# One-pass projections from split operands in a graph block kernel, with the second batch's high part rounded on VectorE

## The chip, the cores and the metric

The kernel runs on one core of one Trainium2 chip. The metric is the device time of one execution in microseconds: the median of the runs shown, each the time of one launch of the whole program. All compute is in one kernel; inputs and the output lie in device memory.

## The reference, cut to what matters

Two batches. `xyz` (here `ctx_4096`) is 512 features by 512 points, `points` (`x`) 256 channels by 512 points, `w` two 256 x 256 matrices. The same `w` serves as centre and neighbour weight, so a block is one projection and one sum over the point and its eight nearest:

```python
sq = jnp.sum(xyz * xyz, axis=1)
d2 = sq[:, :, None] + sq[:, None, :] - 2.0 * jnp.einsum('bdn,bdm->bnm', xyz, xyz)
_, idx = jax.lax.top_k(-d2, k)
...
for i in range(NUM_BLOCKS):
    shortcut = points
    p = _lrelu(points)
    g = _group_point(p, idx_t)
    c = jnp.einsum('oi,bin->bon', w_center[i], p)
    gn = jnp.einsum('oi,bikn->bokn', w_neighbor[i], g)
    points = (c + gn.sum(axis=2)) / (K + 1.0) + shortcut
```

k is 8, the slope of the leaky ReLU 0.01, and a block beyond the second takes the second matrix. Four blocks run twice over (two layers with the same neighbours), so there are eight steps, each over both batches, all in float32.

## The kernel before, in words

Everything lives in SBUF and PSUM between the loads and the stores. Tiles have 128 partitions. Each engine has its own in-order program; semaphores join them. An order written out by hand sets what each engine does when; no planner is involved.

The head finds the neighbours. SyncE loads `xyz` in four tiles per batch, then `x`, then `w`. ScalarE squares tiles (L164), VectorE sums them (L230) and splits the sum into a high part, cast on ScalarE (L169), and the rest (L233). TensorE computes the Gram matrix in float32 (`gram`, L321) and the norms with one-pass matmuls (`norms`, L334 and L339). `norms(0)` stands ahead of the Gram matmuls of tile t = 2. ScalarE adds the norms up (`pair_norms`, L178), VectorE forms the keys (`key_row`, L251), TensorE transposes the upper triangle (L346) and ScalarE copies it back (L187). VectorE's `nearest` takes the eight largest (L261), marks them (L263) and turns marks into a 0/1 mask (L266). TensorE transposes the mask (L353) and adds the identity with one more matmul per row tile (L356); ScalarE copies the result as `near` (L199). TensorE transposes the weights (L419), ScalarE copies them as `wT` (L211).

A step s of batch b is:

- `project` (L360 to 367, TensorE): `p` times `wT` in float32 into two PSUM banks, 8 matmuls of 256 columns per batch. A float32 matmul is two instructions in the trace.
- `split_hi` (L193, ScalarE) and `split_lo` (L274, VectorE): the projection as a high part of type float32r and the remainder. A float32r operand passes TensorE once.
- `mix_tile` (L369 to 379, TensorE): for each half o of the channels, 4 matmuls with `proj_hi` and 4 with `proj_lo` against `near`, 512 columns each.
- `update` (L281, VectorE): mix / 9 plus `points`; `leaky` (L238, VectorE): the next `p`.

```python
with pe.Fori(1, STEPS) as s:
    for b in range(B):
        project(b, s, lambda t: wT[:, slot, t, :])
    for b in range(B):
        for o in range(CT):
            mix_tile(b, s, o)
```

So TensorE projects batch 0, then batch 1, and mixes batch 0, then batch 1; the other engines work on one batch while TensorE works on the other. Each batch has its own banks: 0 to 3 for the mixes, 4 to 7 for the projections. GpSimd only fills constants at the start. Step 0 is written out; its projections and mixes stand between the mask transposes.

## Time and profile before

| what | value |
|---|---|
| median of 3 runs | 148.77 us |
| lowest and highest | 148.16 and 150.9 us |
| span of the profiled execution, first to last instruction | 146.5 us |
| instructions in it | 1747 |
| TensorE, VectorE, ScalarE, GpSimd busy | 141.6, 88.2, 36.4, 1.2 us |

The profile has one execution's own time as its span; a run's time holds in addition what lies around the first and last instruction, so the median stands 2.3 us above the span. In rows, PE is TensorE, PEld its weight load, DVE VectorE, ACT ScalarE, POOL GpSimd, SP SyncE. A group's mean is the length of one instruction's record; records overlap on pipelined engines, so the spacing of starts tells what one costs in a row of them.

### The profile page before, as it was taken

The page shows a single profiled execution, that of the slowest core. Times are in us where ns is not written, and L with a number is a line of the kernel's source. Part 1 is how long each engine was busy: PE and PEld are TensorE (multiplying, and loading weights), DVE is VectorE, ACT ScalarE, POOL GpSimd, SP SyncE. Part 2 cuts the span into 40 slices and gives each one's busy share as a digit, 9 for nine tenths or more (in the row PEclk, how much of TensorE's full clock was granted, in tenths as well). Part 3 has the DMA queues.
Part 4 walks back from the last instruction along what each step waited for, and adds up shares of the span by engine and source line. Part 5 has one row for each costly group of instructions (what it writes and reads, how often), then busy time and mean ns, then how long its engine had stood idle before and what let it go on. Part 6 is the DMA issues. An engine that isn't in the chain of part 4 may idle for free.

```text
span 146.5 us, 1747 instructions
## 1 busy us (share of the span) xinstructions
PE 141.6 (97%) x661; PEld 115.2 (79%) x661; DVE 88.2 (60%) x145; ACT 36.4 (25%) x69; POOL 1.2 (1%) x9
## 2 busy tenths in 40 slices
PE   6999999999999999999999999999999999999991
PEld 1566568888788888888888888888888888888880
...
GB/s 152 339 396 116 0 0 0 4 2 0 0 4 0 0 0 0 0 0 0 0 0 0 0 0 0 0 0 0 0 0 0 0 0 0 0 0 0 0 143 143
DMA packets 2819, 4.76 MB, mean 33 GB/s; under 512 B 256, under 2 KB 768, under 8 KB 2816
## 3 DMA queue, kind: packets, MB, share of 16 engines
...
q8 instruction: 2, 0.03, 0.1%
q14 instruction: 1, 0.01, 0.0%
...
## 4 chain that ended last, share of the span: by engine, by line
PE 92%; DMA 3%; DVE 1%; ACT 1%; SPq 1%; issue 0%
PE bank L376 40%; PE bank L365 38%; PE bank L321 9%; DMA xyz_sb<-in_ctx_dram 3%; PE bank L334 1%; PE bank L353 1%; PE bank L346 1%; SPq L135 1%; PE bank L339 1%; PE bank L419 1%; DVE square_sum L230 0%; DVE square_sum_lo L233 0%; DVE points L281 0%; ACT squares L164 0%; ACT square_sum_hi L169 0%
## 5 line engine op out<-in xcount | busy, mean ns | idle before, releaser
L365 PE MATMUL bank<-wT,p 128*128 (+1 forms) x256 | 56.8, 379 | 0.1
L365 PEld LDWEIGHTS bank<-wT,p 128*128 128x128 f32 x256 | 48.4, 190 | 7.0 <-issue 0.3
L193 ACT CAST proj_hi<-bank 128x512 fp32r<-128x512 f32 x32 | 18.8, 587 | 84.8 <-PE bank L365 84.8
L274 DVE TENSOR_TENSOR proj_lo<-bank,proj_hi 128x512 fp32r<-128x512 f32 x32 | 21.9, 691 | 28.2 <-ACT proj_hi L193 28.2
L376 PE MATMUL bank<-near,proj_hi 128*128 128x512 f32 x128 | 35.8, 402 | 0.0
L376 PE MATMUL bank<-near,proj_lo 128*128 128x512 f32 x128 | 34.2, 389 | 0.0
L281 DVE SCALAR_TENSOR_TENSOR points<-bank,points 128x512 f32<-128x512 f32 x32 | 22.1, 692 | 17.0 <-PE bank L376 17.0
L376 PEld LDWEIGHTS bank<-near,proj_lo 128*128 128x128 f32 x128 | 24.0, 188 | 5.1
L376 PEld LDWEIGHTS bank<-near,proj_hi 128*128 128x128 f32 x128 | 23.9, 188 | 4.7
L238 DVE SCALAR_TENSOR_TENSOR p<-points 128x512 f32<-128x512 f32 x32 | 22.0, 691 | 1.0
L321 PE MATMUL bank<-xyz_sb 128*128 128x512 f32 (+3 forms) x64 | 18.5, 444 | 0.0
L321 PEld LDWEIGHTS bank<-xyz_sb 128*128 128x128 f32 x64 | 11.3, 195 | 6.8 <-issue 3.1
L261 DVE MAX8 top<-keys 128x8 f32<-128x512 f32 x8 | 5.5, 684 | 0.0
L263 DVE MATCH_REPLACE8 marked<-top,keys 128x512 bf16<-128x512 f32 x8 | 5.4, 676 | 0.0
L164 ACT ACTIVATE squares<-xyz_sb 128x512 f32<-128x512 f32 x8 | 4.7, 623 | 2.2 <-DMA xyz_sb<-in_ctx_dram 2.2
L199 ACT CAST near<-bank 128x512 fp32r<-128x512 f32 x8 | 4.2, 602 | 1.2 <-PE bank L353 1.2
L251 DVE SCALAR_TENSOR_TENSOR keys<-bank,norm_pair 128x512 f32<-128x512 f32 (+3 forms) x8 | 3.6, 486 | 1.2 <-PE bank L321 1.2
L230 DVE TENSOR_TENSOR square_sum<-squares 128x512 f32<-128x512 f32 x2 | 1.4, 692 | 4.0 <-ACT squares L164 4.0
L178 ACT ACTIVATE norm_pair<-bank,norm_col 128x512 f32<-128x512 f32 (+3 forms) x8 | 3.6, 528 | 0.9 <-PE bank L339 0.9
L384 PE MATMUL bank<-zeros 128*128 128x512 bf16 x5 | 2.3, 629 | 1.2 <-DVE zeros L285 1.2
L230 DVE TENSOR_TENSOR square_sum<-square_sum,squares 128x512 f32<-128x512 f32 x4 | 2.8, 692 | 0.8 <-ACT squares L164 0.6
L187 ACT COPY keys<-bank 128x128 f32<-128x128 f32 (+2 forms) x6 | 1.8, 380 | 5.1 <-PE bank L346 5.1
...
## 6 DMA issues: line engine op xcount, KB each, us to landing
...
```

What stands on the lines that cost most here:

```text
L164: nc.scalar.activation(squares[b][:, t, :], xyz_sb[b][:, t, :], ACT.Square).then_inc(squared[b], 1)
L193: nc.scalar.copy(proj_hi[b][:, h * HALF:(h + 1) * HALF, :], proj_ps[b][h][:, :].rearrange("q (t c) -> q t c", c=C)).then_inc(hi_ready[b], 1)
L199: nc.scalar.copy(near[b][:, :, rows(r)], maskT_ps[b][r][:, :].rearrange("q (t n) -> q t n", n=P)).then_inc(near_ready[b], 1)
L230: nc.vector.tensor_tensor(square_sum[b][:, t - 1, :], first, squares[b][:, t, :], ALU.add).then_inc(summed[b], 1)
L238: return nc.vector.scalar_tensor_tensor(out=p[b][:, t, :], in0=points[b][:, t, :], scalar=SLOPE, in1=points[b][:, t, :], op0=ALU.mult, op1 ...
L261: nc.vector.max(out=top8[:, b, r, :], in_=keys[b][:, r, :]).then_inc(top8_found, 1)
L263: nc.vector.match_replace(out=marked[:, b, r, :], in_to_replace=top8[:, b, r, :], in_values=keys[b][:, r, :], imm_value=TAKEN).then_inc(to ...
L274: nc.vector.tensor_tensor(proj_lo[b][:, tiles, :], proj_ps[b][h][:, :].rearrange("q (t c) -> q t c", c=C), proj_hi[b][:, tiles, :].bitcast ...
L281: nc.vector.scalar_tensor_tensor(out=points[b][:, t, :], in0=mix_ps[b][t][:, :], scalar=1.0 / (NEIGHBOURS + 1), in1=points[b][:, t, :], op ...
L321: return nc.tensor.matmul(gram_ps[b][r][:, 0:N - r * P], xyz_sb[b][:, t, rows(r)], xyz_sb[b][:, t, r * P:N], start=(t == 0), stop=(t == DT ...
L365: mm = nc.tensor.matmul(to, p[b][:, t, rows(m)], weight(t), start=(t == 0), stop=(t == CT - 1))
L376: mm = nc.tensor.matmul(mix_ps[b][o][:, :], part[:, m, rows(o)], near[b][:, m, :], start=(part is proj_hi[b] and m == 0), stop=(part is pr ...
```

## The change

Step 0 keeps its float32 projection, now of `p_up` and weights that are laid out transposed before the launch. From step 1 on, `p` and the weights (with the 1/9 in them) are each split. `p_hi` is p scaled by 1 - 2^-13 and rounded to float32r, `p_neg_lo` is p_hi - p, and `p_mid` their combination; likewise `w_hi`, `w_neg_lo`, `w_mid`. Three float32r products then stand for W p: main (`p_hi w_hi` plus `p_neg_lo w_neg_lo`, in banks 4 and 5) and mid (`p_mid w_mid`, banks 6 and 7), both shared by the two batches. ScalarE scales main out of its bank (`scale_main`), VectorE subtracts mid (`join`), and the joined projection is split as before, now from SBUF. `points` stay in PSUM banks 0 to 3 from step 1 on: ScalarE seeds them and the mixes accumulate onto them, so `update` is gone from the loop and `p` is made by `slope` on ScalarE and `p_up_tile` on VectorE. Batch 0's `p_hi` is rounded on ScalarE, batch 1's on VectorE; `p_mid` is made on GpSimd.

In the head, the weight transposes, the mask instruction and the identity matmuls go. ScalarE forms `near` from the marks with a Relu, GpSimd adds the identity, ScalarE and GpSimd prepare the weight parts, and `norms(0)` moves from t = 2 to t = 3.

Constants, where tiles now lie, and GpSimd (removed helpers stand in the kernel above; ScalarE's and GpSimd's preparation of the weight parts, six and four instructions of 128x512 ahead of step 0's projection, is left out):

```diff
+UP = 2.0 ** 12
+EPS = 2.0 ** -12
+SHRINK = 1.0 - 2.0 ** -13
...
+        p_slope = [squares[b][:, 0:CT, :] for b in range(B)]
...
+        main_up = [xyz_sb[b][:, 0:DT // 2, :].rearrange("q t (j c) -> q (t j) c", c=C) for b in range(B)]
...
+        points = [[bank[0], bank[1]], [bank[2], bank[3]]]
+        first_proj_ps = [[bank[4], bank[5]], [bank[6], bank[7]]]
+        main_ps = [bank[4], bank[5]]
+        mid_ps = [bank[6], bank[7]]
...
+            def p_mid_tile(b, t, s):
+                pool.wait_ge(p_neg_lo_ready[b], nth(s, t))
+                nc.gpsimd.tensor_tensor(p_mid[b][:, t, :], p_hi[b][:, t, :].bitcast(F32),
+                                        p_neg_lo[b][:, t, :].bitcast(F32), ALU.add).then_inc(p_mid_ready[b], 1)
...
+            with pool.Fori(1, STEPS) as s:
+                for b in range(B):
+                    for t in range(CT):
+                        p_mid_tile(b, t, s)
```

ScalarE:

```diff
+            def seed(b, t):
+                act.wait_ge(points_up_ready[b], t + 1)
+                nc.scalar.mul(points[b][t][:, :], points_up[b][:, t, :], EPS).then_inc(seeded[b], 1)
+            def slope(b, t, s):
+                act.wait_ge(mixed[b], (s - 1) * CT + t + 1)
+                nc.scalar.mul(p_slope[b][:, t, :], points[b][t][:, :], UP * SLOPE).then_inc(slope_ready[b], 1)
+            def p_hi_tile(b, t, s):
+                act.wait_ge(p_up_ready[b], nth(s, t))
+                nc.scalar.mul(p_hi[b][:, t, :], p_up[b][:, t, :], SHRINK / UP).then_inc(p_hi_ready[b], 1)
+            def scale_main(b, h, s):
+                act.wait_ge(main_done[b], nth(s, h))
+                nc.scalar.mul(main_up[b][:, tiles_of(h), :], main_ps[h][:, :].rearrange("q (t c) -> q t c", c=C),
+                              1.0 + EPS).then_inc(main_up_ready[b], 1)
+            def split_hi(b, h, s):
+                act.wait_ge(proj_ready[b], nth(s, h))
+                nc.scalar.copy(proj_hi[b][:, tiles_of(h), :], proj[b][:, tiles_of(h), :]).then_inc(hi_ready[b], 1)
+            def second_half(s):
+                scale_main(0, 0, s)
+                scale_main(0, 1, s)
+                split_hi(0, 0, s)
+                split_hi(0, 1, s)
+                scale_main(1, 0, s)
+                scale_main(1, 1, s)
+                split_hi(1, 0, s)
             square(0)
...
+            act.wait_ge(x_loaded[1], 16)
+            x_up(1)
+            p_hi_tile(0, 0, 1)
+            seed(0, 0)
+            p_hi_tile(0, 1, 1)
+            seed(0, 1)
+            seed(1, 0)
+            seed(1, 1)
+            second_half(1)
+            with act.Fori(2, STEPS) as s:
+                slope(0, 0, s)
+                split_hi(1, 1, s - 1)
+                slope(0, 1, s)
+                p_hi_tile(0, 0, s)
+                p_hi_tile(0, 1, s)
+                slope(1, 0, s)
+                slope(1, 1, s)
```

VectorE:

```diff
+            def first_points(b, t):
+                dve.wait_ge(x_up_ready[b], t + 1)
+                dve.wait_ge(mixed[b], t + 1)
                 nc.vector.scalar_tensor_tensor(
-                    out=points[b][:, t, :], in0=mix_ps[b][t][:, :], scalar=1.0 / (NEIGHBOURS + 1),
-                    in1=points[b][:, t, :], op0=ALU.mult, op1=ALU.add).then_inc(updated[b], 1)
+                    out=points_up[b][:, t, :], in0=points[b][t][:, :], scalar=UP / (NEIGHBOURS + 1),
+                    in1=points_up[b][:, t, :], op0=ALU.mult, op1=ALU.add).then_inc(points_up_ready[b], 1)
+            def second_p_up(b, t):
+                dve.wait_ge(points_up_ready[b], t + 1)
+                nc.vector.scalar_tensor_tensor(
+                    out=p_up[b][:, t, :], in0=points_up[b][:, t, :], scalar=SLOPE, in1=points_up[b][:, t, :],
+                    op0=ALU.mult, op1=ALU.max).then_inc(p_up_ready[b], 1)
+            def p_up_tile(b, t, s):
+                dve.wait_ge(slope_ready[b], nth(s - 1, t))
+                nc.vector.scalar_tensor_tensor(
+                    out=p_up[b][:, t, :], in0=points[b][t][:, :], scalar=UP, in1=p_slope[b][:, t, :],
+                    op0=ALU.mult, op1=ALU.max).then_inc(p_up_ready[b], 1)
+            def p_hi_tile(b, t, s):
+                dve.wait_ge(p_up_ready[b], nth(s, t))
+                nc.vector.tensor_scalar(out=p_hi[b][:, t, :], in0=p_up[b][:, t, :], scalar1=SHRINK / UP, scalar2=None,
+                                        op0=ALU.mult).then_inc(p_hi_ready[b], 1)
+            def p_neg_lo_tile(b, t, s):
+                dve.wait_ge(p_hi_ready[b], nth(s, t))
+                nc.vector.scalar_tensor_tensor(
+                    out=p_neg_lo[b][:, t, :], in0=p_hi[b][:, t, :].bitcast(F32), scalar=UP, in1=p_up[b][:, t, :],
+                    op0=ALU.mult, op1=ALU.subtract).then_inc(p_neg_lo_ready[b], 1)
+            def join(b, h, s):
+                dve.wait_ge(main_up_ready[b], nth(s, h))
+                dve.wait_ge(mid_done[b], nth(s, h))
+                nc.vector.tensor_tensor(proj[b][:, tiles_of(h), :], main_up[b][:, tiles_of(h), :],
+                                        mid_ps[h][:, :].rearrange("q (t c) -> q t c", c=C),
+                                        ALU.subtract).then_inc(proj_ready[b], 1)
...
+            def split_lo(b, h, s):
+                dve.wait_ge(hi_ready[b], 2 * s + h + 1)
+                nc.vector.tensor_tensor(proj_lo[b][:, tiles_of(h), :], proj[b][:, tiles_of(h), :],
+                                        proj_hi[b][:, tiles_of(h), :].bitcast(F32), ALU.subtract).then_inc(lo_ready[b], 1)
+            def projection(s):
+                join(0, 0, s)
+                join(0, 1, s)
+                split_lo(0, 0, s)
+                split_lo(0, 1, s)
+                join(1, 0, s)
+                join(1, 1, s)
...
+            first_split_lo(1)
+            first_points(0, 0)
+            second_p_up(0, 0)
+            first_points(0, 1)
+            second_p_up(0, 1)
+            p_neg_lo_tile(0, 0, 1)
+            p_neg_lo_tile(0, 1, 1)
+            for t in range(CT):
+                first_points(1, t)
+                second_p_up(1, t)
+                p_hi_tile(1, t, 1)
+                p_neg_lo_tile(1, t, 1)
```

TensorE:

```diff
+            def project(b, s, w):
+                for h in range(2):
+                    if b == 1:
+                        pe.wait_ge(main_up_ready[0], nth(s, h))
+                    for t in range(CT):
+                        if h == 0:
+                            pe.wait_ge(p_hi_ready[b], nth(s, t))
+                        for i in range(HALF):
+                            nc.tensor.matmul(main_ps[h][:, i * C:(i + 1) * C], p_hi[b][:, t, rows(h * HALF + i)],
+                                             w_hi[:, w, t, :], start=(t == 0 and i == 0), stop=False, skip_group_check=True)
+                        if h == 0:
+                            pe.wait_ge(p_neg_lo_ready[b], nth(s, t))
+                        for i in range(HALF):
+                            mm = nc.tensor.matmul(main_ps[h][:, i * C:(i + 1) * C], p_neg_lo[b][:, t, rows(h * HALF + i)],
+                                                  w_neg_lo[:, w, t, :], start=False, stop=(t == CT - 1),
+                                                  skip_group_check=True)
+                    mm.then_inc(main_done[b], 1)
+                for h in range(2):
+                    if b == 1:
+                        pe.wait_ge(proj_ready[0], nth(s, h))
+                    for t in range(CT):
+                        if h == 0:
+                            pe.wait_ge(p_mid_ready[b], nth(s, t))
+                        for i in range(HALF):
+                            mm = nc.tensor.matmul(mid_ps[h][:, i * C:(i + 1) * C], p_mid[b][:, t, rows(h * HALF + i)],
+                                                  w_mid[:, w, t, :], start=(t == 0 and i == 0), stop=(t == CT - 1),
+                                                  skip_group_check=True)
+                    mm.then_inc(mid_done[b], 1)
...
+            def mix(b, o, s):
+                for h in range(2):
+                    for part, ready in ((proj_hi[b], hi_ready[b]), (proj_lo[b], lo_ready[b])):
+                        if o == 0:
+                            pe.wait_ge(ready, 2 * s + h + 1)
+                        for i in range(HALF):
+                            m = h * HALF + i
+                            mm = nc.tensor.matmul(points[b][o][:, :], part[:, m, rows(o)], near[b][:, m, :],
+                                                  start=False, stop=(h == 1 and part is proj_lo[b] and i == HALF - 1),
+                                                  skip_group_check=True)
+                mm.then_inc(mixed[b], 1)
...
                 pe.wait_ge(xyz_loaded[0][t], 16)
-                if t == DT // 2:
-                    pe.wait_ge(consts_ready, 5)
+                if t == DT - 1:
+                    pe.wait_ge(consts_ready, 6)
...
-                        mix_tile(b, s, o)
+                first_mix(1, o)
+            pe.wait_ge(w_mid_ready, W_COUNT)
+            for b in range(B):
+                project(b, 1, 1)
+            for b in range(B):
```

Where instructions stand. First VectorE, one turn of the step loop before the change (L281 `update`, L238 `leaky`, L274 `split_lo`; the number at a name is the batch, at a bank its index):

```order
L281 SCALAR_TENSOR_TENSOR points0<-bank0,points0 128x512
L238 SCALAR_TENSOR_TENSOR p0<-points0 128x512
...
L281 SCALAR_TENSOR_TENSOR points0<-bank1,points0 128x512
L238 SCALAR_TENSOR_TENSOR p0<-points0 128x512
L281 SCALAR_TENSOR_TENSOR points1<-bank2,points1 128x512
L238 SCALAR_TENSOR_TENSOR p1<-points1 128x512
...
L274 TENSOR_TENSOR proj_lo0<-bank4,proj_hi0 128x512
...
L274 TENSOR_TENSOR proj_lo0<-bank5,proj_hi0 128x512
L274 TENSOR_TENSOR proj_lo1<-bank6,proj_hi1 128x512
L274 TENSOR_TENSOR proj_lo1<-bank7,proj_hi1 128x512
```

The same turn after it (L430 `split_lo`, L404 `p_up_tile`, L416 `p_neg_lo_tile`, L410 `p_hi_tile`, L424 `join`, whose output lies in the former `xyz_sb`; L404 reads the slope tile in `squares`):

```order
L430 TENSOR_TENSOR proj_lo1<-xyz_sb1,proj_hi1 128x512
...
L404 SCALAR_TENSOR_TENSOR p_up0<-bank0,squares0 128x512
...
L430 TENSOR_TENSOR proj_lo1<-xyz_sb1,proj_hi1 128x512
...
L404 SCALAR_TENSOR_TENSOR p_up0<-bank1,squares0 128x512
L416 SCALAR_TENSOR_TENSOR p_neg_lo0<-p_hi0,p_up0 128x512 x2
L404 SCALAR_TENSOR_TENSOR p_up1<-bank2,squares1 128x512
L410 TENSOR_SCALAR p_hi1<-p_up1 128x512
L416 SCALAR_TENSOR_TENSOR p_neg_lo1<-p_hi1,p_up1 128x512
...
L424 TENSOR_TENSOR xyz_sb0<-xyz_sb0,bank6 128x512
L424 TENSOR_TENSOR xyz_sb0<-xyz_sb0,bank7 128x512
...
L430 TENSOR_TENSOR proj_lo0<-xyz_sb0,proj_hi0 128x512
...
L430 TENSOR_TENSOR proj_lo0<-xyz_sb0,proj_hi0 128x512
```

A turn had 12 instructions and has 18; the high part's remainder of the previous step's batch 1 now stands at its head, between the p of batch 0.

Next ScalarE, the end of step 0 and the first turn of the loop before:

```order
L199 CAST near1<-bank4 128x4x128
L199 CAST near1<-bank5 128x4x128
...
L193 CAST proj_hi0<-bank4 128x512
...
L193 CAST proj_hi0<-bank5 128x512
L193 CAST proj_hi1<-bank6 128x512
L193 CAST proj_hi1<-bank7 128x512
```

And after it, from the end of step 0 into step 1 (L263 `x_up`, L276 `p_hi_tile`, L268 `seed`, L280 `scale_main`):

```order
L253 ACTIVATE near1<-bank5,taken_bias 128x4x128
L263 ACTIVATE points_up1<-x_sb1 128x512 x2
L276 ACTIVATE p_hi0<-p_up0 128x512
L268 ACTIVATE bank0<-points_up0 128x512
L276 ACTIVATE p_hi0<-p_up0 128x512
L268 ACTIVATE bank1<-points_up0 128x512
L268 ACTIVATE bank2<-points_up1 128x512
L268 ACTIVATE bank3<-points_up1 128x512
L280 ACTIVATE xyz_sb0<-bank4 128x512
L280 ACTIVATE xyz_sb0<-bank5 128x512
```

The four seeds stand ahead of the first scale_main of step 1.

Last TensorE, the projections of one turn before, with the first mix behind them:

```order
L365 MATMUL bank4<-wT,p0 128x256
...
L365 MATMUL bank4<-wT,p0 128x256 x3
L365 MATMUL bank5<-wT,p0 128x256 x4
L365 MATMUL bank6<-wT,p1 128x256 x4
L365 MATMUL bank7<-wT,p1 128x256 x4
L376 MATMUL bank0<-near0,proj_hi0 128x512 x4
L376 MATMUL bank0<-near0,proj_lo0 128x512 x4
```

And after:

```order
L543 MATMUL bank4<-w_hi,p_hi0 128x256 x2
L548 MATMUL bank4<-w_neg_lo,p_neg_lo0 128x256 x2
...
L543 MATMUL bank4<-w_hi,p_hi0 128x256 x2
...
L543 MATMUL bank5<-w_hi,p_hi0 128x256 x2
...
L559 MATMUL bank6<-w_mid,p_mid0 128x256 x4
L559 MATMUL bank7<-w_mid,p_mid0 128x256 x4
L543 MATMUL bank4<-w_hi,p_hi1 128x256 x2
L548 MATMUL bank4<-w_neg_lo,p_neg_lo1 128x256 x2
...
L559 MATMUL bank6<-w_mid,p_mid1 128x256 x4
...
L583 MATMUL bank0<-near0,proj_hi0 128x512 x2
L583 MATMUL bank0<-near0,proj_lo0 128x512 x2
```

Banks 4 to 7 served one batch each in pairs; now batch 1's main products go to banks 4 and 5 that batch 0's have filled, and its mid products to banks 6 and 7.

## Rows read from the trace of the kernel before

**Rows 1.** The page: engines (busy us, share, instructions) and the last chain's shares.

```profile
PE 141.6 (97%) x661; PEld 115.2 (79%) x661; DVE 88.2 (60%) x145; ACT 36.4 (25%) x69; POOL 1.2 (1%) x9
...
PE 92%; DMA 3%; DVE 1%; ACT 1%; SPq 1%; issue 0%
```

**Rows 2.** The chain that ended last, in order of time: start us, us, what.

```profile
9.02 1.02 PE bank L334 x8
...
25.57 0.87 PE bank L419 x8
...
30.97 0.06 PE bank L356
...
44.11 6.91 PE bank L365 x32
51.02 7.27 PE bank L376 x32
...
136.06 7.28 PE bank L376 x32
```

**Rows 3.** Busy time by stretch, one projection and one mix stage of the loop.

```profile
44.11:51.02 6.91, 6.91 (x34) 6.08 (x33) 3.46 (x5) 1.76 (x3) 0.00 (x0) 1.00 0.00 0
51.02:58.28 7.26, 7.26 (x33) 6.00 (x33) 4.84 (x7) 0.59 (x1) 0.00 (x0) 1.00 0.00 0
```

**Rows 4.** The page's groups, ScalarE and VectorE: count, busy us, mean ns, idle before.

```profile
L193 ACT CAST proj_hi<-bank 128x512 fp32r<-128x512 f32 x32 | 18.8, 587 | 84.8 <-PE bank L365 84.8
...
L281 DVE SCALAR_TENSOR_TENSOR points<-bank,points 128x512 f32<-128x512 f32 x32 | 22.1, 692 | 17.0 <-PE bank L376 17.0
```

**Rows 5.** Timeline, 9 to 10 us, weight loads: start us, us, engine, line.

```profile
9.21 0.19 PEld L334 LDWEIGHTS bank<-ones,square_sum_hi 128*128 128x128 f32 x1
...
9.76 0.19 PEld L334 LDWEIGHTS bank<-ones,square_sum_lo 128*128 128x128 f32 x1
```

**Rows 6.** Timeline, back-to-back and dependent instructions; a step's end on TensorE and VectorE.

```profile
18.17 1.29 DVE L238 SCALAR_TENSOR_TENSOR p<-points 128x512 f32<-128x512 f32 x2
...
31.43 2.06 ACT L199 CAST near<-bank 128x512 fp32r<-128x512 f32 x4
...
80.12 1.07 PE L376 MATMUL bank<-near,proj_lo 128*128 128x512 f32 x4
...
81.23 0.69 DVE L281 SCALAR_TENSOR_TENSOR points<-bank,points 128x512 f32<-128x512 f32 x1 [0.51 <-PE bank L376]
...
81.95 0.69 DVE L238 SCALAR_TENSOR_TENSOR p<-points 128x512 f32<-128x512 f32 x1
```

**Rows 7.** Groups by form, VectorE's mask instruction.

```profile
L266 DVE TENSOR_SCALAR mask<-marked 128x512 bf16<-128x512 bf16 x8 | 2.4, 294 | 0.3
```

**Rows 8.** Timeline, GpSimd: all that it does is within 0.24 to 2.0 us.

```profile
0.27 0.10 POOL L464 MEMSET const-float32-1.0<- 128x1 f32 x1
...
0.88 0.21 POOL L152 MEMSET ident<- 128x128 f32 x1
...
1.70 0.29 POOL L156 TENSOR_SCALAR_AFFINE_SELECT ident_bf<-ident_bf 128x128 bf16<-128x128 bf16 x1
```

**Rows 9.** Timeline, 3 to 18 us: norms and keys of the first batch.

```profile
3.55 5.11 PE L321 MATMUL bank<-xyz_sb 128*128 128x512 f32 x16
...
8.18 0.69 DVE L233 TENSOR_TENSOR square_sum_lo<-square_sum,square_sum_hi 128x512 fp32r<-128x512 f32 x1 [0.68 <-ACT square_sum_hi L169]
...
10.72 1.78 ACT L178 ACTIVATE norm_pair<-bank,norm_col 128x512 f32<-128x512 f32 x4 [0.43 <-PE bank L339]
...
12.38 0.63 ACT L169 CAST square_sum_hi<-square_sum 128x512 fp32r<-128x512 f32 x1
13.04 0.69 DVE L233 TENSOR_TENSOR square_sum_lo<-square_sum,square_sum_hi 128x512 fp32r<-128x512 f32 x1 [1.52 <-ACT square_sum_hi L169]
...
14.86 1.68 DVE L251 SCALAR_TENSOR_TENSOR keys<-bank,norm_pair 128x512 f32<-128x512 f32 x4
...
17.34 0.82 PE L346 MATMUL bank<-ident,keys 128*128 128x128 f32 x6
```

267 lines of the change are left out of this document (161 added, 106 removed).

## The prediction

> **What bounds the kernel now.** The page comes first: TensorE is busy 97% of a span of 146.5 us, and the chain that ended last runs 92% over it [rows 1]. Next the chain in order of time: from 9.02 us to 143.34 us it stays on TensorE, and the loop shows as seven pairs of pieces, projection (L365) 6.91 us and mix (L376) 7.27 us [rows 2]. A step is thus 14.17 us, and the table of both stretches shows TensorE busy in all of it at a granted clock of 1.00, the upper of its levels, with VectorE busy 8.30 us and ScalarE 2.35 us [rows 3]. The groups say the same from the other side: ScalarE sat idle 84.8 us before L193, always for TensorE [rows 4]. So a step costs what TensorE's instructions cost, until another engine's chain gets longer than them. That is what the change tests: it trades TensorE time for VectorE, ScalarE and GpSimd work.
>
> **Projection matmuls.** Before, 16 float32 matmuls of 256 columns per step are 32 instructions, 6.91 / 32 = 0.216 us each. After, each becomes three one-pass matmuls (L543, L548, L559), 48 instructions of 256 columns. No row has a one-pass matmul of 256 columns. Lower bound: for one-pass matmuls of two columns only the weight load is left, and those loads start at 9.21 and 9.76 us with four between, 0.55 / 5 = 0.110 us each [rows 5]. Upper bound: the mix is one-pass at 512 columns, 7.27 / 32 = 0.227 us; a float32 instruction of 256 columns passes them twice, so a column costs 6.91 us / (32 x 512) = 0.42 ns, and 256 fewer take off 0.108 and leave 0.119 [rows 2]. I take 0.116, nearer the upper end, whose matmuls have columns to pass: 48 x 0.116 = 5.57 us. Mix stays 7.27, the step is 12.84, and seven steps save 7 x (14.17 - 12.84) = 9.3 us.
>
> **What hides the added work.** Per step VectorE gets 18 instructions, ScalarE 14, GpSimd 4. A VectorE instruction of 512 elements takes 0.69 us [rows 4]; the next starts 0.60 after it where it needs nothing from it (two in 1.29 us) and 0.72 after where it does (81.23, 81.95) [rows 6]. Four (p_hi, p_neg_lo of the second batch) wait for the one ahead: 14 x 0.60 + 4 x 0.72 = 11.3 us. p_hi as a float32 tensor_scalar has no row; it lies between 0.29 (the bf16 mask, [rows 7]) and 0.69, and I take 0.69, since all its other float32 neighbours take that. ScalarE: 14 of 0.59 to 0.63 are at most 8.8 us. GpSimd's 128x512 add has no row: its affine_select of 128 elements took 0.29, a memset of one 0.10 and of 128 elements 0.21 [rows 8]. By the memsets 0.10 + 511 x 0.11/127 = 0.54 us, by four affine_selects 1.18 (0.29 each); I take 1.18, the one that reads as well as writes. 4 x 1.18 = 4.7 us. All totals are under 12.84, so cover exists; what counts is order.
>
> The tightest chain closes over the step's end, E, when TensorE has issued the last mix matmul. The result comes 0.20 later (four from 80.12 are issued by 81.03 and VectorE starts at 81.23, [rows 6]), slope on ScalarE 0.59, p_up 0.72, p_hi 0.72, p_neg_lo 0.72: E + 2.95. VectorE's queue is a little later, since it takes tile 0 first: mixed(1,0) at E - 1.82 + 0.20, its slope 0.59, then p_up, p_hi, p_neg_lo, next p_up 0.60 behind, p_hi, and the last p_neg_lo ending at E + 3.2. TensorE fills from E with the first batch's 24 matmuls (2.78) and six of the second: it wants this p_neg_lo at E + 3.48. Slack 0.3 us. VectorE's join of the first batch ends near E + 3.6 and is wanted at 2.78 + 16 x 0.116 = E + 4.6; its proj_lo near E + 4.8, wanted at E + 6.0. p_mid of the second batch's last tile lands near E + 4.3, wanted at E + 4.9. So nothing is late in a steady step.
>
> **The ramp from step 0 to step 1** is not steady. first_points is extra on VectorE, and the seeds stand on ScalarE ahead of scale_main(0,0). With E now the end of the last first_mix: p_neg_lo of batch 0 is done at E - 0.64, then first_points, p_up, p_hi, p_neg_lo of tile 0 and first_points of tile 1 run to E + 2.7, seed(1,1) to 3.4, scale_main to 4.0, and TensorE, which needs that bank from E + 2.78, goes on at 4.1 (a wait that VectorE ended cost it 0.15, 8.87 to 9.02 in [rows 9, 2]). Then p_neg_lo(1,1) is 0.2 late as well. The chain gives 1.3 + 0.2; with p_hi at its lower bound of 0.29 it gives 1.0. I take +1.3; bounds 0 (nothing waits there before the change) and 2.0.
>
> **Before the loop.** The weight transposes go: 0.87 us on the chain; eight identity matmuls go: 8 x 0.056 = 0.45 [rows 2]. Moving norms(0) behind the third tile's gram costs. VectorE's square_sum_lo ended at 8.87 and TensorE had run dry at 8.66; it now does that gram first (2560 columns at L365's 0.216 per 256, 2.16 us), so the norms end near 12.3 instead of 10.6. norm_pair, 1.78 us on ScalarE, then ends near 14.3, the cast at 12.38 moves to 14.2, square_sum_lo at 13.04 to 14.8, and VectorE's in-order first_p and keys with it: keys done near 18.4 instead of 16.54. TensorE waited for those keys at 17.34; it would come at 17.0 and go on at 18.5, +1.2 us [rows 9]. The mask instruction that goes (8 x 0.29, [rows 7]) lets VectorE catch up before marks are wanted; the weight scaling on ScalarE (six of 0.6, spaced 0.48 as in [rows 6]) lies where it would otherwise wait for batch 1's Gram matmuls. GpSimd's add of the identity lies beside projections. Head: -0.87 - 0.45 + 1.2 = -0.1, bounds -1.2 and +1.5. The last copy on ScalarE is 0.59 for 0.69: -0.1.
>
> **Sum.** -9.3 + 1.3 - 0.1 - 0.1 = -8.2 us: the execution of 146.5 us becomes 138.3. The median of the runs, 148.77, stands 2.3 above the profiled span, so 140.6 us.
>
> **Rivals.**
>
> *GpSimd and VectorE exclude each other.* In the trace GpSimd is done by 2.0 us, so no row shows one beside the other [rows 8]. After, each p_mid add starts just when VectorE goes on with p_neg_lo, proj_lo or p_hi, which read twice from SBUF or stream one tensor SBUF to SBUF. Suppose such a VectorE instruction and a GpSimd add can only run one after the other. Three of the four adds (P us each) stand ahead of the last p_neg_lo, and only two p_up instructions, reading PSUM, fit beside them (1.2 us); slack takes 0.3. The step becomes 12.84 + 3P - 1.5: at P = 1.18, 14.88 us, seven steps +5.0, the ramp +1.9 with one add in it, head and end -0.2: 148.8 + 6.7 = 155.5 us, slower. At P = 0.9 it is 14.04 and 149.6. The loop stops gaining from P = 0.94, and the kernel is over 2% slower from P = 1.0. At P = 0.54 it costs 0.1 a step. For it: they meet in every step, since the one that waits for p_neg_lo is GpSimd and the one that goes on is VectorE. Against: a short P, which the memsets would allow. The Trainium skill (SBUF — State Buffer, Who interferes with whom) has this as a rule: a VectorE instruction with two SBUF inputs, or in a two-port mode, and a GpSimd instruction that reads SBUF block each other for the whole instruction; no row of before can confirm it. The same skill (GPSIMD Engine Reference, 3.1) gives 4497 ns for a 2048-element add, by which P would be 1.12, as an estimate, and the time 154.
>
> *The other engines' chain is the bound.* The chain from mixed(1,0) to the last p_neg_lo has seven hops from one instruction to the one that waits for it, which I took at 0.03 to 0.04. The hop into TensorE at 9.02 was 0.15 [rows 9]. If each costs that, 7 x 0.11 = 0.8 less the slack of 0.3 makes the step 13.3: 7 x 0.46 = +3.3 on the forecast, the ramp +0.5 with it, 144.4 us. For it: the slack is thin. Against: the mix group ended at 81.19 and VectorE started at 81.23 [rows 6].
>
> *The weight load does not hide behind 256 columns.* Its record is 0.19 us [rows 5]; 48 x 0.19 = 9.1 us a step, +2.2 x 7 on before: 163 us. Against: the loads of [rows 5] start 0.11 apart though their records are as long.
>
> **How the numbers follow.** Forecast 0.55. Exclusion 0.25: its P lies between 0.54 and 1.18 with most weight high, so 0.15 slower, 0.08 within 2%, 0.02 faster. Chain bound 0.15: 0.10 faster, 0.05 within, should two slips add up. Weight load and the rest 0.05: 0.02 slower, 0.03 within. About 2% is what a measurement of this kernel can tell from no change; the edges are 145.8 and 151.7. Faster 0.67, within 0.16, slower 0.17. Low end: 0.110 per matmul takes off 2.0 and a better ramp or head another 1.2, 137.4. High end: 152.5, which leaves out the worse part of exclusion and the weight load, 0.15 or so; the forecast's own range is 137.4 to 143.
>
> **What would show it.** Right: L543, L548, L559 spaced 0.110 to 0.12 with no idle of TensorE inside a loop step, and a step of 12.6 to 13.1 us; one TensorE wait of 1 to 1.5 us in step 1 for main_up; one near 17 us for keys; wrong head if norms(0) costs nothing. Exclusion: p_neg_lo or p_hi of VectorE longer than 0.69, or starting late exactly at a p_mid's end, and TensorE idle before the second batch's L543. The forecast fails if the step is over 13.6 us.

## The result and the profile after

The changed kernel takes 154.93 us, the median of 4 runs (154.37 to 155.37), where the kernel before, run beside it, takes 149.13 us (148.16 to 150.9): a ratio of 1.0405, with a 95% interval of 1.0355 to 1.0455. It is 4% slower. The forecast was 140.6 us with a range up to 152.5, so both sign and range missed. The time is near that of the first rival, exclusion of GpSimd and VectorE; whether its mechanism is the cause is what the experiments test.

The page of the changed kernel: engines, TensorE's clock by slice, and the last chain's shares.

```profile
PE 137.9 (90%) x757; PEld 113.8 (74%) x757; DVE 121.5 (79%) x179; ACT 82.8 (54%) x151; POOL 46.4 (30%) x50
...
PEclk9999999999999599999999999999999999999999
...
PE 53%; DVE 35%; ACT 7%; issue 3%; DVEq 0%; ACTq 0%
```

In [rows 1] TensorE held 92% of the chain; now it has 53% and VectorE 35%. The same page's groups (count, then busy us and mean ns, then idle time before them and who ended it) say which VectorE instructions grew:

```profile
L183 POOL TENSOR_TENSOR p_mid<-p_hi,p_neg_lo 128x512 fp32r<-128x512 f32 x28 | 36.1, 1289 | 65.5 <-DVE p_neg_lo L416 65.5
...
L543 PE MATMUL bank<-w_hi,p_hi 128*128 128x256 f32 x112 | 23.7, 294 | 8.1 <-DVE p_hi L410 5.9
...
L416 DVE SCALAR_TENSOR_TENSOR p_neg_lo<-p_hi,p_up 128x512 fp32r<-128x512 f32 x28 | 27.2, 971 | 1.2
...
L404 DVE SCALAR_TENSOR_TENSOR p_up<-bank,squares 128x512 f32<-128x512 f32 x24 | 16.5, 686 | 6.0 <-ACT squares L272 6.0
...
L424 DVE TENSOR_TENSOR xyz_sb<-xyz_sb,bank 128x512 f32<-128x512 f32 x28 | 17.9, 680 | 0.9 <-PE bank L559 0.9
...
L410 DVE TENSOR_SCALAR p_hi<-p_up 128x512 fp32r<-128x512 f32 x14 | 13.0, 929 | 0.5
```

The instructions that read PSUM for one input (L404, L424) have the length of [rows 4], 0.69. p_neg_lo (two SBUF inputs) is 0.97 in the mean and p_hi 0.93. The chain in order of time, one step from the end of batch 0's mixes on, as start, length, what (the pieces called issue, 0.02 to 0.04 us between instructions, are left out):

```profile
87.40 0.61 ACT squares L272
88.03 0.70 DVE p_up L404
88.76 0.64 ACT p_hi L276
89.42 1.82 DVE p_neg_lo L416
91.24 0.61 DVE p_up L404
91.88 1.04 DVE p_hi L410
92.94 0.69 DVE p_neg_lo L416
93.64 0.61 DVE p_up L404
94.27 1.01 DVE p_hi L410
95.30 0.70 DVE p_neg_lo L416
96.05 0.51 PE bank L548 x2
...
97.51 0.96 PE bank L559 x8
98.47 3.67 PE bank L583 x16
```

Where [rows 2] showed TensorE pieces alone, the chain now spends 8.65 us of each step on other engines (87.40 to 96.05), nearly all of it in VectorE's queue; TensorE works meanwhile until it runs dry. Three links are long, and GpSimd's timeline has an add at each of them:

```profile
89.40 1.29 POOL L183 TENSOR_TENSOR p_mid<-p_hi,p_neg_lo 128x512 fp32r<-128x512 f32 x1 [6.79 <-DVE p_neg_lo L416]
91.32 1.30 POOL L183 TENSOR_TENSOR p_mid<-p_hi,p_neg_lo 128x512 fp32r<-128x512 f32 x1 [0.63 <-DVE p_neg_lo L416]
93.71 1.27 POOL L183 TENSOR_TENSOR p_mid<-p_hi,p_neg_lo 128x512 fp32r<-128x512 f32 x1 [1.10 <-DVE p_neg_lo L416]
```

The p_neg_lo at 89.42 ends 0.55 us after the add that started 0.02 ahead of it; p_hi at 91.88 and 94.27 (1.03 and 1.00 us on VectorE's timeline) ends 0.29 us after the add beside it. TensorE's timeline shows what that costs:

```profile
95.32 0.50 PE L543 MATMUL bank<-w_hi,p_hi 128*128 128x256 f32 x2 [0.98 <-DVE p_hi L410]
96.05 0.51 PE L548 MATMUL bank<-w_neg_lo,p_neg_lo 128*128 128x256 f32 x2 [0.22 <-DVE p_neg_lo L416]
```

The busy table by stretch, as in [rows 3], for a whole step and for the end of step 1's projection. After the stretch and its length come busy us and count of TensorE, its weight loads, VectorE, ScalarE and GpSimd, then the granted clock of TensorE as a share of 2.4 GHz, DMA share and GB/s:

```profile
68.96:83.71 14.75, 13.55 (x81) 11.87 (x81) 13.39 (x19) 7.97 (x15) 5.16 (x4) 1.00 0.00 1
```

```profile
50.47:54.06 3.59, 3.59 (x18) 3.59 (x19) 2.62 (x5) 2.31 (x4) 1.28 (x1) 0.57 0.00 0
```

A step is 14.75 us where it was 14.17. Added up, before to after: the first mix begins at 35.91 for 36.10 (-0.19); from there to the first loop mix 18.32 us (54.23 - 35.91) for 14.92, +3.40; six further steps 88.49 (142.72 - 54.23) for 85.04, +3.45; the end -0.16. That is +6.5, the spans' 153.0 - 146.5. In the second term, +3.40, stands a wait of TensorE for main_up (`xyz_sb` in the row) in step 1, and behind it, from 50.47 on, a granted clock of 0.57:

```profile
49.13 0.50 PE L543 MATMUL bank<-w_hi,p_hi 128*128 128x256 f32 x2 [2.20 <-ACT xyz_sb L280]
```

### The profile page after: what moved, and what is told of

The parts are those of the page before. It is cut to its first block, busy times and chain, and to the rows that moved or that the text cites. A ratio compares the mean times of both kernels' runs of the same rounds, so it can differ in the third digit from the quotient of the medians.

```text
span 153.0 us, 2160 instructions
## 1 busy us (share of the span) xinstructions
PE 137.9 (90%) x757; PEld 113.8 (74%) x757; DVE 121.5 (79%) x179; ACT 82.8 (54%) x151; POOL 46.4 (30%) x50
## 4 chain that ended last, share of the span: by engine, by line
PE 53%; DVE 35%; ACT 7%; issue 3%; DVEq 0%; ACTq 0%
PE bank L583 19%; DVE p_neg_lo L416 13%; PE bank L492 9%; DVE p_hi L410 9%; DVE p_up L404 8%; PE bank L548 5%; PE bank L529 5%; PE bank L559 5%; ACT p_hi L276 3%; PE bank L571 2%; PE bank L543 2%; ACT squares L272 2%; DVE p_up L397 2%; PE bank L597 2%; DVE points_up L391 1%
## 5 line engine op out<-in xcount | busy, mean ns | idle before, releaser
L183 POOL TENSOR_TENSOR p_mid<-p_hi,p_neg_lo 128x512 fp32r<-128x512 f32 x28 | 36.1, 1289 | 65.5 <-DVE p_neg_lo L416 65.5
L543 PE MATMUL bank<-w_hi,p_hi 128*128 128x256 f32 x112 | 23.7, 294 | 8.1 <-DVE p_hi L410 5.9
L285 ACT CAST proj_hi<-xyz_sb 128x512 fp32r<-128x512 f32 x28 | 17.2, 620 | 23.2 <-DVE xyz_sb L424 23.2
L416 DVE SCALAR_TENSOR_TENSOR p_neg_lo<-p_hi,p_up 128x512 fp32r<-128x512 f32 x28 | 27.2, 971 | 1.2
L543 PEld LDWEIGHTS bank<-w_hi,p_hi 128*128 128x128 f32 x112 | 18.2, 195 | 10.1 <-DVE p_hi L410 7.1
L548 PE MATMUL bank<-w_neg_lo,p_neg_lo 128*128 128x256 f32 x112 | 24.0, 297 | 1.6 <-DVE p_neg_lo L416 1.6
L404 DVE SCALAR_TENSOR_TENSOR p_up<-bank,squares 128x512 f32<-128x512 f32 x24 | 16.5, 686 | 6.0 <-ACT squares L272 6.0
L548 PEld LDWEIGHTS bank<-w_neg_lo,p_neg_lo 128*128 128x128 f32 x112 | 18.0, 198 | 3.0 <-DVE p_neg_lo L416 3.0
L430 DVE TENSOR_TENSOR proj_lo<-xyz_sb,proj_hi 128x512 fp32r<-128x512 f32 x28 | 18.6, 688 | 1.3
L424 DVE TENSOR_TENSOR xyz_sb<-xyz_sb,bank 128x512 f32<-128x512 f32 x28 | 17.9, 680 | 0.9 <-PE bank L559 0.9
L280 ACT ACTIVATE xyz_sb<-bank 128x512 f32<-128x512 f32 x28 | 15.9, 595 | 4.5 <-PE bank L548 4.5
L410 DVE TENSOR_SCALAR p_hi<-p_up 128x512 fp32r<-128x512 f32 x14 | 13.0, 929 | 0.5
L276 ACT ACTIVATE p_hi<-p_up 128x512 fp32r<-128x512 f32 x14 | 8.8, 629 | 1.8 <-DVE p_up L404 1.4
```

Source lines behind the costliest of these rows:

```text
L183: nc.gpsimd.tensor_tensor(p_mid[b][:, t, :], p_hi[b][:, t, :].bitcast(F32), p_neg_lo[b][:, t, :].bitcast(F32), ALU.add).then_inc(p_mid_rea ...
L404: nc.vector.scalar_tensor_tensor(out=p_up[b][:, t, :], in0=points[b][t][:, :], scalar=UP, in1=p_slope[b][:, t, :], op0=ALU.mult, op1=ALU.m ...
L410: nc.vector.tensor_scalar(out=p_hi[b][:, t, :], in0=p_up[b][:, t, :], scalar1=SHRINK / UP, scalar2=None, op0=ALU.mult).then_inc(p_hi_ready ...
L416: nc.vector.scalar_tensor_tensor(out=p_neg_lo[b][:, t, :], in0=p_hi[b][:, t, :].bitcast(F32), scalar=UP, in1=p_up[b][:, t, :], op0=ALU.mul ...
L424: nc.vector.tensor_tensor(proj[b][:, tiles_of(h), :], main_up[b][:, tiles_of(h), :], mid_ps[h][:, :].rearrange("q (t c) -> q t c", c=C), A ...
L430: nc.vector.tensor_tensor(proj_lo[b][:, tiles_of(h), :], proj[b][:, tiles_of(h), :], proj_hi[b][:, tiles_of(h), :].bitcast(F32), ALU.subtr ...
```

## The experiments

Each ratio is against runs of the kernel before on the same chip, whose median was 149.05 us for e1 to e4, 148.92 for e5 to e8, 148.81 for e9 and e10. Where an experiment leaves p_mid stale or zero, its output is not the block's; it is read for time alone. e6 and e9 change the kernel before; all others change the changed kernel. "First mix" is the first mix matmul of step 0, "first loop mix" that of step 1.

**e1_quiet_pool.** GpSimd makes p_mid in step 1 only; later steps take the old one.

```diff
-            with pool.Fori(1, STEPS) as s:
-                for b in range(B):
-                    for t in range(CT):
-                        p_mid_tile(b, t, s)
+            for b in range(B):
+                for t in range(CT):
+                    p_mid_tile(b, t, 1)
...
-                            pe.wait_ge(p_mid_ready[b], nth(s, t))
+                            pe.wait_ge(p_mid_ready[b], nth(1, t))
```

> GpSimd makes p_mid only in step 1; from step 2 on TensorE reads those old tiles (that part of the computation is left out), and all else is unchanged. Exclusion between GpSimd and VectorE: p_neg_lo falls from 0.97 us on average to 0.69, p_hi from 0.93 to about 0.43, TensorE has no wait inside a step, the step is 48 x 0.119 + 7.27 = 12.98 us for 14.75, and six steps take 10.6 us off 154.9: 144.3 us. Rival, VectorE's own queue of 18 instructions and its hops are too long whatever GpSimd does: the step stays above 14.2 us and the time above 151 us.

145.15 us, ratio 0.9741 (0.9714 to 0.9768), 0.85 above the 144.3 expected. Steps of 13.03 us, TensorE busy in all of it. Groups by form of VectorE, 60 to 140 us, and then the timelines of VectorE and TensorE, the last p_neg_lo of a step and the matmuls that want it:

```profile
L415 DVE SCALAR_TENSOR_TENSOR p_neg_lo<-p_hi,p_up 128x512 fp32r<-128x512 f32 x24 | 16.6, 690 | 1.0
...
L409 DVE TENSOR_SCALAR p_hi<-p_up 128x512 fp32r<-128x512 f32 x12 | 5.1, 427 | 0.4
```

```profile
77.26 0.69 DVE L415 SCALAR_TENSOR_TENSOR p_neg_lo<-p_hi,p_up 128x512 fp32r<-128x512 f32 x1
...
78.67 0.40 PE L547 MATMUL bank<-w_neg_lo,p_neg_lo 128*128 128x256 f32 x2
```

Taking GpSimd's adds away, with VectorE's own program untouched, brings p_neg_lo back to 0.69 and p_hi to 0.43. That speaks for exclusion, and against the rival of slow hops between engines, which would have kept TensorE waiting. The rows also give the slack of the closing chain: p_neg_lo ends at 77.95, TensorE comes for it at 78.67, 0.72 us. With the adds the same VectorE path, from p_up of batch 0's second tile to this p_neg_lo, is 7.96 us (88.03 to 95.99) for 5.67 here: the pair of p_neg_lo takes 2.60 for 1.48, the two p_hi 0.60 and 0.57 more, together 2.29. Less the slack that is 1.57, and the step is 1.72 longer.

**e2_half_pool.** From step 2 on the add covers 256 of 512 columns.

```diff
-            def p_mid_tile(b, t, s):
+            def p_mid_tile(b, t, s, n=N):
...
-                nc.gpsimd.tensor_tensor(p_mid[b][:, t, :], p_hi[b][:, t, :].bitcast(F32),
+                nc.gpsimd.tensor_tensor(p_mid[b][:, t, 0:n], p_hi[b][:, t, 0:n].bitcast(F32),
...
+            with pool.Fori(2, STEPS) as s:
                 for b in range(B):
                     for t in range(CT):
-                        p_mid_tile(b, t, s)
+                        p_mid_tile(b, t, s, N // 2)
```

> From step 2 on GpSimd's add covers 256 of the 512 columns (the other half of p_mid keeps step 1's values, so part of the computation is left out). Exclusion for the whole instruction: P falls from 1.29 to about 0.7 us, and the step is 12.98 + 3 x 0.7 - 1.5 = 13.6 us, time 148 us. If a meeting costs a fixed amount whatever the length of the add, the step stays near 14.7 us and the time near 154 us.

144.56 us, ratio 0.971 (0.966 to 0.9759); the step is 13.11, and the expectation missed. The timelines of GpSimd and VectorE:

```profile
85.71 0.74 POOL L183 TENSOR_TENSOR p_mid<-p_hi,p_neg_lo 128x256 fp32r<-128x256 f32 x1 [7.36 <-DVE p_neg_lo L419]
```

```profile
84.94 2.05 DVE L419 SCALAR_TENSOR_TENSOR p_neg_lo<-p_hi,p_up 128x512 fp32r<-128x512 f32 x2
```

The collision is still there: 2.05 us for a pair that e1 has in 1.48 (59.86 us), here with an add of 0.74. The two p_hi grow by 0.04 only (0.47), since the p_up ahead of them, which reads PSUM, covers most of a short add. So the path is 0.65 us longer than in e1, and the slack of 0.72 takes that up: the step is 13.11, beside 13.03. What was wrong in the expectation is the slack of 0.3 us, which had been worked out with p_hi at 0.69. So the price isn't proportional to the adds: most of it comes once the slack is gone.

**e3_pmid_on_dve.** VectorE makes p_mid itself, GpSimd nothing in the loop.

```diff
+            def p_mid_tile(b, t, s):
+                dve.wait_ge(p_neg_lo_ready[b], nth(s, t))
+                nc.vector.tensor_tensor(p_mid[b][:, t, :], p_hi[b][:, t, :].bitcast(F32),
+                                        p_neg_lo[b][:, t, :].bitcast(F32), ALU.add).then_inc(p_mid_ready[b], 1)
...
+                for t in range(CT):
+                    p_mid_tile(0, t, s)
...
+                for t in range(CT):
+                    p_mid_tile(1, t, s)
```

The same stands in step 1, and GpSimd's loop is gone.

> VectorE makes p_mid right behind p_neg_lo, GpSimd nothing from step 1 on. Exclusion: although VectorE gets four more instructions a step, it is freed of the waits; 22 instructions at 0.60 to 0.72 us, p_hi at 0.43, are 13.3 us, the step lies between 13.3 and 13.9 us, time 145 to 149 us. Rival, VectorE's work as such is the bound and GpSimd relieved it: four instructions more make the step 14.75 + 2.4 = 17.2 us, time 170 us.

151.19 us (150.57 to 152.02), ratio 1.0154 (1.0102 to 1.0205), step 14.38. Both numbers missed. The chain from a mix on:

```profile
58.44 0.69 DVE p_neg_lo L412
59.14 1.20 DVE p_mid L418 x2
60.34 0.61 DVE p_up L400
60.98 0.44 DVE p_hi L406
61.44 0.69 DVE p_neg_lo L412
...
65.12 0.61 DVE xyz_sb L425
65.78 1.34 PE bank L568 x8
67.12 3.67 PE bank L592 x16
```

No VectorE instruction is longer than alone, so no exclusion; but four more of 0.60 to 0.69 stand in its queue. TensorE waits twice in a step: for the last p_neg_lo, which has two of them ahead of it (the bracket is 0.23 us at 63.98), and for the join (L425), which has all four (0.34 at 65.78). The 13.44 us that VectorE is busy would still fit into 14.38; its place in the queue does not. Here the order decides, not the total: the add is dear on either engine.

**e4_phi_on_act.** Batch 1's p_hi is rounded on ScalarE, as batch 0's is; that is the part of the change that the title names, undone.

```diff
+                p_hi_tile(1, 0, s)
+                p_hi_tile(1, 1, s)
                 second_half(s)
...
                     p_up_tile(1, t, s)
-                    p_hi_tile(1, t, s)
+                for t in range(CT):
                     p_neg_lo_tile(1, t, s)
```

In step 1 the two p_hi stand on ScalarE between and behind batch 1's seeds.

> Batch 1's p_hi is rounded on ScalarE as batch 0's is: the part of the change named for VectorE is undone. Exclusion: two of VectorE's instructions that GpSimd blocks (1.02 us each) go, p_neg_lo of batch 1 can still be blocked once; the step falls by 0.9 to 1.8 us to between 13.0 and 13.9, time 145 to 149.5 us. Rival, the place of p_hi is indifferent because ScalarE's queue takes it no sooner: step 14.6 to 14.9, time within 1.5 us of 154.9.

149.44 us over 10 runs, ratio 1.0014 (0.9981 to 1.0046), step 13.57. VectorE's and GpSimd's timelines:

```profile
61.02 2.60 DVE L420 SCALAR_TENSOR_TENSOR p_neg_lo<-p_hi,p_up 128x512 fp32r<-128x512 f32 x2
...
67.50 2.26 DVE L434 TENSOR_TENSOR proj_lo<-xyz_sb,proj_hi 128x512 fp32r<-128x512 f32 x2
```

```profile
65.69 2.92 POOL L183 TENSOR_TENSOR p_mid<-p_hi,p_neg_lo 128x512 fp32r<-128x512 f32 x2 [0.69 <-DVE p_neg_lo L420]
```

Exclusion moves instead of going: the first pair of p_neg_lo still takes 2.60, proj_lo is hit now, and here GpSimd waits too (2.92 for two adds of 1.29 alone). TensorE no longer waits for p_neg_lo but for p_mid, 0.25 us at 68.67. Since p_hi meets no add any more, a step is 1.18 us shorter. Rounding on VectorE thus costs 5.5 us of the whole by the medians (154.93 to 149.44, of different chips): six steps give 6.8, but step 1 loses, since p_hi stands there ahead of scale_main on ScalarE. TensorE waits 3.71 us for main_up, and the way from first mix to first loop mix is 20.21 us for 18.32. With p_hi on ScalarE the kernel is level with before.

**e5_pool_writes_only.** GpSimd fills p_mid with zeros, 1024 elements per instruction, and reads nothing; the mid product is left out by that. A memset in the add's place tests which side of the memory the two engines dispute.

```diff
-        p_mid = [sb(f"p_mid{b}", [P, CT, N], F32R) for b in range(B)]
+        p_mid = [sb(f"p_mid{b}", [P, CT, 2 * N], F32R) for b in range(B)]
...
-                nc.gpsimd.tensor_tensor(p_mid[b][:, t, :], p_hi[b][:, t, :].bitcast(F32),
-                                        p_neg_lo[b][:, t, :].bitcast(F32), ALU.add).then_inc(p_mid_ready[b], 1)
+                nc.gpsimd.memset(p_mid[b][:, t, :].bitcast(F32), 0.0).then_inc(p_mid_ready[b], 1)
...
-            with pool.Fori(1, STEPS) as s:
+            for s in range(1, STEPS):
```

> GpSimd fills 1024 elements a partition instead of adding 512: it waits and signals as before, reads nothing from SBUF and writes p_mid (zeros, so the mid product is left out) and as much of a spare tile. By the earlier memsets it takes 0.10 + 1023 x 0.11/127 = 1.0 us. If what collides is the second read of VectorE with GpSimd's reads, p_neg_lo stays at 0.69 us also beside it, and only p_hi, which took 0.43 us alone and so runs twice as fast as p_neg_lo, may grow; step 13.0 to 13.6 us, time 145 to 148 us. If any GpSimd access blocks any VectorE access to SBUF, p_neg_lo reaches 1.5 us or more and the step is near 13.03 + 3 x 1.0 - 2.05 = 14.0 us, time 151 us.

141.2 us, ratio 0.9488 (0.9423 to 0.9553), step 13.03. The step is as expected if reads collide with reads. The time lies below the 145 to 148 expected: those start from e1's time, in which step 1 still had the adds. The page's groups:

```profile
L183 POOL MEMSET p_mid<- 128x1024 f32 x28 | 26.4, 956 | 60.9 <-DVE p_neg_lo L415 60.9
...
L415 DVE SCALAR_TENSOR_TENSOR p_neg_lo<-p_hi,p_up 128x512 fp32r<-128x512 f32 x28 | 19.3, 690 | 1.2
...
L409 DVE TENSOR_SCALAR p_hi<-p_up 128x512 fp32r<-128x512 f32 x14 | 9.4, 669 | 0.5
```

The memsets of 0.96 us start just as the adds did, beside p_neg_lo and into p_hi. p_neg_lo stays at 0.69: it collides with GpSimd's reads alone. p_hi goes from e1's 0.43 to 0.67: it collides with writes as well, though at this length the slack hides it. The Trainium skill (SBUF — State Buffer, Who interferes with whom) says that a VectorE instruction with two SBUF inputs contends with a GpSimd instruction that reads SBUF and not with one that only writes it, and that a two-port mode contends with GpSimd; the runs agree in both halves. Alone, p_hi takes 427 ns for 512 elements where p_neg_lo takes 690. The Trainium skill (VectorE: DVE Perf Modes, Mode 2×_2P) has that doubled rate: an instruction with a single SBUF input of 32 bits can use both ports.

**e7_no_pmid and e8_seeds_later.** In e7, p_mid is zero from the head on and GpSimd does nothing in any step, the first too; again the mid product is left out. e8 is e7 with the seeds of batch 1 behind scale_main(0, ·) on ScalarE.

```diff
+            for b in range(B):
+                nc.gpsimd.memset(p_mid[b][:, :, :].bitcast(F32), 0.0).then_inc(p_mid_ready[b], 1)
...
-            with pool.Fori(1, STEPS) as s:
-                for b in range(B):
-                    for t in range(CT):
-                        p_mid_tile(b, t, s)
...
```

```diff
             seed(0, 1)
+            scale_main(0, 0, 1)
+            scale_main(0, 1, 1)
             seed(1, 0)
             seed(1, 1)
-            second_half(1)
+            split_hi(0, 0, 1)
...
```

> GpSimd makes no p_mid at all, not in step 1 either; it is filled with zeros in the head, so the mid product is left out. Against the kernel with the quiet GpSimd from step 2 on (145.2 us) only the ramp of step 1 differs. Exclusion: there p_neg_lo(0,1) falls from 1.7 to 0.69 and two p_up from 1.28 to 0.69 us, TensorE's wait of 2.3 us in step 1 falls to 0.9 to 1.3, time 143.0 to 144.0. Rival, the ramp is the seeds on ScalarE ahead of scale_main: time stays at 145.2.

> As the kernel without p_mid adds, and in step 1 ScalarE does scale_main of batch 0 ahead of batch 1's two seeds. If the seeds set the rest of the ramp, TensorE's wait falls by another 0.6 us or more and the time by as much; if VectorE's chain of points_up, p_up, p_hi, p_neg_lo sets it, the time stays within 0.3 us of the kernel without p_mid adds.

e7: 140.97 us, ratio 0.9479 (0.9403 to 0.9556); e8: 140.63, 0.9468 (0.9392 to 0.9544), the same within scatter. e7 against e1 is only the adds of step 1: 4.2 us, where 1.2 to 2.2 was expected. TensorE's timeline in e7, and then in e8:

```profile
47.62 0.51 PE L541 MATMUL bank<-w_hi,p_hi 128*128 128x256 f32 x2 [0.45 <-ACT xyz_sb L278]
```

```profile
48.05 0.50 PE L552 MATMUL bank<-w_neg_lo,p_neg_lo 128*128 128x256 f32 x2 [0.22 <-DVE p_neg_lo L420]
```

The wait of 2.20 us is one of 0.45 once GpSimd is quiet. In e7 it ends as the prediction told: first_points on VectorE, then seed(1, 1) and scale_main on ScalarE. Letting scale_main pass the seeds only turns it into a wait for p_neg_lo(1,1), and the way from first mix to first loop mix stays (14.69 and 14.68 us). So both ways are about equally late, and what they share is VectorE's queue of step 1; the seeds by themselves cost nothing. Between e1 and e7 this way falls by 3.8 us (18.48 to 14.69): some 2.3 are collisions and 1.5 the clock, below; the remaining 0.3 lies ahead of the first mix (36.45 and 36.11).

**e6_direct_three and e9_direct_early_w.** The other way to three products: the kernel before, with `p_hi` cast on ScalarE, `p_lo = p - p_hi` on VectorE, and `p_hi w_hi + p_hi w_lo + p_lo w_hi` in one bank. The product of both low parts is left out. No join, no scale_main, no GpSimd work in the loop. e9 also rounds w_hi ahead of split_hi(0, 0).

```diff
+            def project3(b, s, slot):
...
+                    for k, (part, w) in enumerate(((p_hi[b], w_hi), (p_hi[b], w_lo), (p_lo[b], w_hi))):
...
+                    for t in range(CT):
+                        dve.wait_ge(p_hi_ready[b], (s - 1) * CT + t + 1)
+                        nc.vector.tensor_tensor(p_lo[b][:, t, :], p[b][:, t, :], p_hi[b][:, t, :].bitcast(F32),
+                                                ALU.subtract).then_inc(p_lo_ready[b], 1)
...
```

> The kernel before with the loop's float32 projection replaced by p_hi w_hi + p_hi w_lo + p_lo w_hi in one bank group (the product of the two low parts is left out); p_hi on ScalarE, p_lo on VectorE, nothing on GpSimd in the loop; the head is the one of before. If the gain of one-pass products is real and GpSimd was what hid it, the step is 48 x 0.119 + 7.27, as measured without GpSimd 13.03 us; 7 x 1.14 = 8.0 off the kernel before, ramp +0.3: 141.4 us. If VectorE (16 instructions a step) is late instead, the step is over 13.6 us and the time over 145 us.

> As the kernel with the direct three products, but ScalarE rounds w_hi ahead of step 0's split, so GpSimd's two w_lo instructions (2.99 us from 40.45 on) end before VectorE's ramp. Exclusion: there p at 41.17 falls from 1.12 to 0.69 us and the two p_lo from 2.38 to 1.46, TensorE's wait of 1.2 us in step 1 goes, time 140.9 us for 142.2. Rival, the ramp is the longer chain as such: 142.2.

e6: 142.17 us, ratio 0.9565 (0.9516 to 0.9614), 0.8 above what was expected. e9: 140.93 over 6 runs, ratio 0.9467 (0.944 to 0.9494), as expected; it keeps all but the low by low product and is faster than both kernels. Its chain:

```profile
44.73 5.75 PE bank L388 x48
50.48 7.28 PE bank L400 x32
57.76 5.75 PE bank L388 x48
```

48 one-pass matmuls are 5.75 us, 0.120 each, and the step 13.03: the same as in e1, e5, e7. That is TensorE's own price of this idea, with nothing late. In e6 GpSimd's two w_lo (2.99 us from 40.45 on) fell beside step 1's p_lo, a pair of which took 2.38 us, and TensorE waited 1.04 us for p_hi; in e9 that pair takes 1.46, and TensorE has no wait there.

**e10_norms_back.** `norms(0)` ahead of the third tile's gram, as before the change.

```diff
-                if t == DT - 1:
+                if t == DT // 2:
```

> The changed kernel with norms(0) back ahead of the third tile's Gram matmuls; nothing else differs. By the term of the sum, TensorE's gap before the key transposes, 1.83 us from matmul to matmul at 16.77, falls by 1.2 to about 0.6 and the first mix starts that much sooner: 153.7 us for 154.9. If the keys' wait is covered by something else later, the first mix starts as before at 35.9 and the time stays.

153.14 us over 6 runs, ratio 1.0304 (1.0261 to 1.0347) where after's was 1.0405. The first mix came at 35.56 for 35.91, 0.35 us and not 1.2. But the two executions did not get their input at the same time. ScalarE's square of the fourth tile, in after and then in e10:

```profile
6.02 0.63 ACT L223 ACTIVATE squares<-xyz_sb 128x512 f32<-128x512 f32 x1 [0.26 <-DMA xyz_sb<-in_ctx_dram]
```

```profile
7.10 0.63 ACT L223 ACTIVATE squares<-xyz_sb 128x512 f32<-128x512 f32 x1 [1.44 <-DMA xyz_sb<-in_ctx_dram]
```

With that tile 1.08 us later, e10's norms begin at 9.97 where those of before, in the same order, began at 9.02 [rows 2]; from there to the first key transpose it is 8.33 us in e10 (to 18.30) and 8.32 in before (to 17.34, [rows 9]). With the tile as early as in before, the transposes would have come near 17.35, by an estimate from these rows, 1.25 ahead of after's 18.60. So e10 doesn't refute the 1.2.

The execution was 1.7 us shorter than after's. The rest, 1.35 us, is in the stretch that was quoted of after, between the last p_neg_lo wait of step 1 and the first loop mix:

```profile
50.11:52.35 2.24, 2.24 (x18) 2.24 (x19) 2.15 (x4) 1.67 (x4) 1.30 (x1) 1.00 0.00 0
```

The same 18 matmuls take 2.24 us at a clock of 1.00 and 3.59 at 0.57 in after, though TensorE had waited alike before them, 2.17 and 2.20 us. In that execution the clock thus gives more than the edit. Of e10's six runs two have a mean clock of 0.989 and take 153.69 and 154.45 us, the others (0.997 to 1.00) take 152.29 to 153.14; all four of after have 0.987 or 0.988.

## Why the prediction was wrong

**What bounds the kernel.** Right for before, and the question it set (until another engine's chain gets longer) was the one that decided.

**Projection matmuls.** Right mechanism, mis-sized: 0.120 us a matmul for 0.116, its upper bound of 0.119. The step that TensorE alone sets is 13.03 for 12.84, 7 x 0.19 = 1.3 us of the miss.

**What hides the added work.** This is the step that failed. Every VectorE instruction was priced at 0.60 or 0.72 whatever GpSimd did beside it, and exclusion left to a rival with a chance of 0.25. In the run p_neg_lo is up to 1.82 and p_hi 1.03 beside an add. With E at 90.83, where the mixes have been issued, the closing chain, forecast to end at E + 3.2 and wanted at E + 3.48, ends at E + 5.2 and is wanted at E + 3.6 (30 x 0.120): 1.6 late instead of 0.3 early, and the step is 14.75 for 13.03. Without the adds (e1) it ends 0.72 early, so the path itself was priced high. GpSimd's add was taken at 1.18, the upper bound, with 1.12 as an estimate beside it, and measured 1.29: the affine_selects that bounded it were not an upper bound. p_hi was taken at 0.69, from its neighbours, and is 0.43 alone. Weighing the chances, P near its upper end was called likely; with it the rival gave a slower kernel, and for the rival the change's own order spoke: the add starts exactly when VectorE goes on. Its chance was too low.

**The ramp.** Forecast +1.3. Without the adds (e5) the way from the first mix to the first loop mix is 14.68 us (35.93 to 50.61), which is 0.9 over a step of 13.03 and the 0.75 that stood there before: inside the bounds, on the path that was told, with a wait of 0.48. With them it is 18.32. Of the 3.64 us between, 1.35 is clock and some 2.3 is collision, in p_neg_lo (1.82 at 42.40) and in two p_up that read SBUF twice (1.29 and 1.26 at 44.86 and 47.97). The wait for main_up was forecast at 1 to 1.5 us and is 2.20.

**Before the loop, the end.** -0.19 and -0.16 for -0.1 and -0.1. The head's total was right, and the wait for keys came as told:

```profile
18.60 0.87 PE L514 MATMUL bank<-ident,keys 128*128 128x128 f32 x6 [1.23 <-DVE keys L367]
```

That is 1.26 us after the 17.34 of before, for the +1.2 that moving norms(0) was priced at; e10, with its late tile, can't weigh against it.

**The rivals.** Exclusion's sum was 155.5 us: seven steps +5.0, ramp +1.9, head and end -0.2. Measured: 7 x 0.58 = +4.1, ramp +2.8 (18.32 - 14.92 - 0.58), head and end -0.35, 154.9. Its mechanism was right; the closeness is partly luck: P was higher and the matmuls dearer than it had, the slack larger, and the clock's 1.35 us stood in no term. The chain bound by 0.15 us hops fell with e1: hops in the chain are 0.02 to 0.05 (88.01 to 88.03) and the unblocked step is TensorE's. The weight load hides behind 256 columns, spaced 0.120 us; that rival's sum, 148.8 + 7 x 2.2, should have read 164 and not 163.

Without any collision the forecast's own sum, with the terms as measured in e5, is -8.0 (7 x 1.14), +0.9, -0.3: -7.4, a span of 139.1. That is e5's span.
